# Three images' remainders in one prefix tile, and one rounding of activations moved from GpSimd to VectorE, in an eight-core vision-tower kernel

## The chip, the cores and the metric

The program runs on the eight cores of one Trainium2 chip. Each core has the engines TensorE (PE; its weight loads are PEld), VectorE (DVE), ScalarE (ACT), GpSimd (POOL) and SyncE (SP, which only issues DMA here). The metric is the device time of the slowest core in microseconds, as a median over runs. A change of this kernel is told from none when it is about 2% of the time (19 us) or more.

## The reference

64 images of 196 patches go through two transformer layers of width 192 with 12 heads. What the change touches is the first layer's embedding and its linear attention, which keeps a running sum over the tokens before:

```python
tokens = einsum('npd,hd->nph', patches, W) + b          # 64 x 196 patches of 768 pixels
x_norm = rmsnorm(layernorm(tokens), ln_w); latent = silu(x_norm @ w_comp)
q, k, v = split(latent @ w_qkv)
q = rope(rmsnorm(q, qn_w)); k = rope(rmsnorm(k, kn_w)); q_f = elu(q) + 1; k_f = elu(k) + 1
kv_input = einsum('blhd,blhe->blhde', k_f, v) * gate * dt
kv_states = cumsum(kv_input / (df + 1e-08), axis=1) * df    # over the tokens of an image
z_states = cumsum(k_f * dt / (df + 1e-08), axis=1) * df
out = einsum('blhd,blhde->blhe', q_f, kv_states) / sum(q_f * z_states)
```

The feed-forward part of the first layer needs a quantile of the absolute weights (`thresh = quantile(abs(W), sparsity)`). The last layer's feed-forward part rounds its activations: `hq = round(clip(gelu(x1) / a, -8, 7))`, and then multiplies them by rounded weights.

## The kernel before

Each core owns 25 of the 196 token positions, in all 64 images. For the linear attention it also needs, of each image, the sum of k and v products over the positions ahead of its own, up to 171 of them (`PREFIX`), so it computes keys and values for those by itself.

**Phase P** does this. The unit is a tile of 128 tokens, and 171 = 128 + 43 (`SEG`). Before, two images (a pair) make a block of three tiles: the first 128 tokens of one image, the first 128 of the other, and in between a tile with the 43 left of either image, one in rows 0 to 42 and one in rows 64 to 106. There are 32 pairs and so 32 steps (N = 32), 96 tiles. In step n PE embeds tiles (`embed`, L599: pixels are the weights that are loaded, six matrices deep, two passes each in fp32), makes the latent of step n (L728), the keys and values of step n - 1 (`project`, L608) and the sums of step n - 2 (`sum_state`, L628). Nothing is scheduled by a planner: each engine's program is written out in order for a step (`for n, front_, middle, back in steps()`), and semaphores tie the engines.

PE's order in a step: embed tile 1; a count of the quantile search (L639); embed tile 2; `project(n-1)`; embed tile 0 of step n + 1; transpose the normalised tokens (L713); `sum_state(n-2)`; wait for ACT's copy of the transposed tokens; latent (L728). PSUM has two banks for embedded tiles, so PE runs two tiles ahead of DVE's `add_bias` (L1142) at most.

`sum_state` writes one PSUM bank: rows 0 to 63 are the first image of the pair, rows 64 to 127 the second. For each of three groups of four heads (`HG`) it issues four products: image one over the 128 rows of tile 0, image two over the 128 rows of tile 2, image one over rows 0 to 63 of the mixed tile, image two over rows 64 to 127 of it. Each is two passes in the trace.

Beside this runs a binary search for the quantile: ACT counts (L739), PE sums the counts (L639), DVE keeps a bit (L1148, L1150). 31 counts must be made, one at each step's end and one more within every third step (`plan`). In the last steps DVE marks and reduces whole weight arrays (L1256, L1428, L1261), and in step N and after the core's own first tokens are computed (`embed_own`, `own_...`).

At the start (step 1) DVE's `prepare` builds tables from the position tables, and `prepare_search` converts the weights for the search once they are loaded. SP issues nearly all loads, ACT the small ones.

**Phase A** does the attention and feed-forward part for the core's own tokens, five images to a tile (125 rows of 128), two tiles to a couple, seven couples. PE embeds the next couple at the start of a body (L1597). **Phase C** is the last layer with T attention units and L couples of feed-forward; its end is a hand-written `tail()` on each engine. There `whole_hidden` on POOL (L3337, L3338) scales and rounds the activations of couple L - 2; DVE normalises couple L - 1 with L3534, L3542, L3549, which PE's `turn_x` (L3074) waits for.

## Time and profile before

| | us |
|---|---|
| median of three runs | 945.3 |
| lowest run | 944.98 |
| the profiled execution | 944.5 |
| its span on the slowest core (core 0) | 942.7 |
| spans of the eight cores | 930.9 to 942.7 |
| PE busy in the span | 828.9 (88%) |
| DVE, ACT, POOL busy | 632.5, 500.6, 426.1 |

Phase P takes the first 460 us of core 0, phase A goes to about 640 us, and the rest is phases B and C. The page's times are from one execution on the slowest core; "idle before" names how long an engine stood still ahead of an instruction and what ended that.

### The profile page before, as it was taken

What the parts mean: (1) busy time and instruction counts of PE and PEld (TensorE: products, weight loads), DVE (VectorE), ACT (ScalarE), POOL (GpSimd) and SP (SyncE); (2) the same over time, 40 slices, a digit from 0 to 9 for tenths busy, and PEclk for the clock granted to TensorE, in tenths of its full rate; (3) what the DMA queues carried; (4) which work ended last, traced back from release to release, by engine and by line L of the source; (5) the groups of instructions that cost most, each with busy time, mean ns of one, the idle gap of its engine ahead of it and who ended that gap; (6) DMA issues with size and microseconds to landing.
All of it is one profiled execution on the core that took longest, in us unless ns stands there. A gap on an engine that the chain in (4) does not pass through costs nothing. (4 is left out here: it accounts for less than half of the span.)

```text
span 942.7 us, 18908 instructions; the slowest of 8 cores (930.9 to 942.7 us)
## 1 busy us (share of the span) xinstructions
PE 828.9 (88%) x6443; PEld 686.3 (73%) x6443; DVE 632.5 (67%) x2239; ACT 500.6 (53%) x1212; POOL 426.1 (45%) x772
## 2 busy tenths in 40 slices
PE   4898999999999999895579998999978975999984
PEld 4776777778778787674456876877867975889863
DVE  3887787887777788777373575674543775576665
ACT  2677787677887875342333424433317731366662
POOL 2244444554444446356554544644354721124444
PEclk9999999999999999998688999999989987798985
DMA  7522222212222222310100000020006001101101
GB/s 219 163 90 102 101 102 102 100 53 101 102 102 102 102 102 101 118 35 1 34 34 34 2 18 1 3 63 2 1 1 142 26 25 26 29 22 26 33 14 30
DMA packets 28090, 57.94 MB, mean 61 GB/s; under 512 B 10145, under 2 KB 21498, under 8 KB 23930
## 3 DMA queue, kind: packets, MB, share of 16 engines
q1 hardware_dynamic: 26330, 56.38, 19.0%
q8 instruction: 51, 0.84, 0.4%
q10 hardware_dynamic: 1664, 0.36, 0.2%
q14 instruction: 45, 0.37, 0.1%
HBM read 54.20 MB, written 2.53 MB: 60 GB/s over the span
## 5 line engine op out<-in xcount | busy, mean ns | idle before, releaser
L599 PE MATMUL banks<-p_w_tok_centred,a_shared 128*128 128x192 f32 x1152 | 208.2, 334 | 13.5 <-DMA a_shared<-pre_pixels 13.5
L599 PEld LDWEIGHTS banks<-p_w_tok_centred,a_shared 128*128 128x128 f32 x1152 | 194.9, 194 | 32.1 <-DMA a_shared<-pre_pixels 13.8
L1002 POOL TENSOR_TENSOR p_k_rotated<-p_k_rotated,p_r_k 128x576 f32<-128x576 f32 x32 | 37.4, 1170 | 111.5 <-DVE p_r_k L1392 111.5
L608 PE MATMUL banks<-p_w_latent_outputs,p_lat 128*128 128x432 f32 x192 | 79.2, 550 | 9.4 <-DVE p_lat L1304 9.4
L1142 DVE TENSOR_TENSOR p_xc<-banks,p_b_tok_centred 128x192 f32<-128x192 f32 x96 | 33.4, 353 | 76.7 <-PE banks L599 75.5
L739 ACT ACTIVATE p_below<-a_shared,p_trial_key 128x1152 bf16<-128x1152 f32 x64 | 79.7, 1248 | 0.5 <-DVE p_trial_key L1150 0.4
L765 ACT ACTIVATE p_junk<-p_xc 128x192 f32<-128x192 f32 x96 | 34.5, 360 | 60.5 <-DVE p_xc L1142 59.4
L608 PEld LDWEIGHTS banks<-p_w_latent_outputs,p_lat 128*128 128x128 f32 x192 | 36.6, 197 | 35.4 <-issue 23.7
L1025 POOL TENSOR_TENSOR p_k_rotated<-p_k_cos_part,p_k_sin_part 128x576 f32<-128x576 f32 x32 | 45.0, 1407 | 28.7 <-DVE p_k_sin_part L1338 28.7
L628 PE MATMUL banks<-p_v_weighted,p_k_features 128*64 128x68 f32 (+1 forms) x768 | 54.5, 249 | 3.2 <-DVE p_k_features L1328 2.9
L628 PEld LDWEIGHTS banks<-p_v_weighted,p_k_features 128*64 128x64 f32 (+1 forms) x768 | 38.4, 135 | 21.2 <-issue 6.2
L852 ACT ACTIVATE p_xn<-p_xc,p_r_x 128x192 f32<-128x192 f32 x96 | 36.7, 444 | 31.6 <-POOL p_r_x L1020 31.4
L1585 PE MATMUL banks<-a_xf_t,f_w_gu 96*128 96x256 f32 (+1 forms) x224 | 50.7, 371 | 3.0 <-DVE a_gated L2111 2.4
L728 PE MATMUL banks<-p_xn_t,f_w_comp 96*128 96x384 f32 x128 | 49.8, 512 | 2.6 <-ACT p_xn_t L873 2.6
L1585 PEld LDWEIGHTS banks<-a_xf_t,f_w_gu 96*128 96x128 f32 x224 | 39.0, 193 | 8.6 <-DVE a_gated L2111 2.6
L2118 DVE TENSOR_TENSOR a_scores<-banks,f_mask 128x384 f32<-128x384 f32 x52 | 25.3, 549 | 21.3 <-PE banks L1613 21.3
L1338 DVE TENSOR_TENSOR p_k_sin_part<-banks,f_row 128x96 f32<-128x96 f32 x192 | 39.3, 245 | 0.0
L1011 POOL TENSOR_TENSOR p_v_weighted<-p_v_raw,p_gate 128x576 f32<-128x576 f32 x32 | 37.8, 1181 | 2.5
L1401 DVE SCALAR_TENSOR_TENSOR p_gate<-p_gate 128x36 f32<-128x36 f32 x32 | 33.1, 1034 | 3.3
L1019 POOL TENSOR_SCALAR p_r_x<-p_square_sums 128x3 f32<-128x3 f32 x32 | 6.3, 196 | 63.9 <-ACT p_junk L765 63.7
L1335 DVE TENSOR_TENSOR p_k_cos_part<-banks,f_row 128x192 f32<-128x192 f32 x96 | 33.6, 350 | 2.3 <-PE banks L608 2.0
L2421 PE MATMUL banks<-a_shared,b_gelu 128*128 128x193 f32 x156 | 29.7, 350 | 5.5 <-DVE b_h_new L2605 4.5
(528 smaller groups left out, 2108.5 us busy)
## 6 DMA issues: line engine op xcount, KB each, us to landing
a_shared<-pre_pixels SPq DMA_DIRECT2D x31, 1152.0 KB, 5.1
a_pixels<-pixels SPq DMA_DIRECT2D x6, 768.0 KB, 4.6
c_h_in<-h_after_b SPq DMA_DIRECT2D x26, 48.0 KB, 2.3
c_h_res<-h_after_b SPq DMA_DIRECT2D x26, 48.0 KB, 2.2
h_after_b<-b_h_new SPq DMA_DIRECT2D x13, 93.8 KB
a_shared<-pre_pixels SPq DMA_DIRECT2D x3, 384.0 KB, 10.0
a_shared<-q_w SPq DMA_DIRECT2D x2, 576.0 KB, 12.4
c_w<-l_w SPq DMA_DIRECT2D x2, 576.0 KB, 8.1
```

The source lines that it names most:

```text
L599: last = pe.matmul(h_p(n, c), pixels[:, p, k, c * 128:(c + 1) * 128], w_c[:, k, :], start=(k == 0), stop=(k == PIX_T - 1))
L608: pe.matmul(proj_p[:, c, :], lat[:, c * 128:(c + 1) * 128], w_k[:], start=True, stop=True)\
L628: last = pe.matmul(state_p[image, g * 4 * VE:(g + 1) * 4 * VE], k_f[tokens, p, c, 4 * g:4 * g + 4, :].rearrange("p a b -> p (a b)"), v_f[t ...
L728: last = pe.matmul(lat_p, F.w_comp[:, k, :], xn_t[:, k, :], start=(k == 0), stop=(k == KT - 1))
L739: return nc.scalar.activation(below[:, m, :], key[:, m, :], ACT.Sign, bias=trial[:, m:m + 1], scale=-1.0, accum_out=to)
L765: nc.scalar.activation(junk[:, c], xc[:, c, :], ACT.Square, accum_out=ss[:, p, c:c + 1]).then_inc(squared, 1)
L852: nc.scalar.activation(xn[:, c, :], xc[:, c, :], ACT.Copy, scale=r_x[:, p, c:c + 1]).then_inc(xn_ready, 1)
L1002: tt(heads(k_x), heads(k_x), r_k[:].unsqueeze(2).broadcast_to([128, C, DH]), ALU.mult).then_inc(scaled, 1)
L1011: tt(v_f[:, p, :, :, 0:DH].rearrange("p c h e -> p (c h) e"), heads(v_raw), G[4].unsqueeze(2).broadcast_to([128, C, DH]), ALU.mult)
L1025: tt(heads(k_x), heads(k_c), heads(k_s), ALU.add).then_inc(kx_ready, 1)
L1338: last = tt(k_s[:, c, :, a:a + 8], k_heads[:, c, :, b:b + 8], F.row[:, 1 + c, K_SIN + a:K_SIN + a + 8].unsqueeze(1).broadcast_to([128, H, ...
L1585: last = pe.matmul(gu_p[j % 2][:, part * N2:part * N2 + w], w_gu[:, k, part, j * 128:(j + 1) * 128], xf_t[:, k, 0:w], start=(k == 0), stop ...
```

## The change

**Tiles.** 22 images are taken as singles, two from each of 11 pairs; 21 groups are formed of a whole pair and one single image, and one single is left over. A group has four tiles: 128 tokens of each of its three images, and one tile for all three remainders: rows 0 to 42 and 64 to 106 for the pair, the gaps (rows 43 to 63 and 107 to 127, 42 rows) for the single. The tiles (`TILES`) are 21 x 4 + 2 = 86, and are taken three at a time in N = 29 steps (`P_STEPS`); the last step has two. A remainder of 43 doesn't fit a gap of 42: the last key of the images 1, 2 and 3 of each five goes to the three rows that were free in the core's own tiles. `mask`, the position tables and the key weights follow.

**New work.** GpSimd copies the single's remainder into the gaps (`join_remainders`, one copy of 252 elements a partition, and up to three of six elements that keep last keys), one step ahead of that tile's embedding, and PE waits for it. GpSimd makes a second copy of the mixed tile's values in which only the single's rows are not zero (`v_single`). GpSimd also writes the last keys into the own pixels (`put_last_keys`), and PE's embedding of own tiles waits for that in place of the load. The singles' pixels are loaded apart from the pair's. The position tables come in 20 small loads, issued by SP behind the second block (before: three loads issued by ACT).

**Sums.** The order in `sum_state` is now image by image, and only a step whose tiles include a mixed one has sums: 22 of 29 steps (none for steps 1, 5, 9, 13, 17, 21, 25). DVE's `state_kept` takes them out in one or two instructions. Key features and values have three buffers. The search makes its extra count in every other step.

**Last stage.** `whole_hidden(L - 2)` leaves POOL's tail; `hidden(L - 2)` does the same two instructions on DVE, between `stats_between(L)` and `norm_start(L)`.

The core of the diff:

```diff
+def groups_of_three():
+
+    pairs = range(PAIRS_OF_IMAGES)
+    parted = [m for m in pairs if last_key_is_own(2 * m) and last_key_is_own(2 * m + 1)][:PAIRS_OF_IMAGES - GROUPS]
+    single = [i for m in parted for i in (2 * m, 2 * m + 1)]
+    return list(zip([m for m in pairs if m not in parted], single)) + [(single[-1] // 2, None)], single[-1]
...
+TILES = [tile for m, i in THREES[:-1] for tile in ((2 * m,), (2 * m + 1,), (i,), (2 * m, 2 * m + 1, i))] \
+    + [(ODD_ONE,), (None, ODD_ONE, None)]
+P_STEPS = -(-len(TILES) // PT)
...
-                if n % 3 == 0 and i != HIGH_BITS and i < SEARCHED:
+                if n % 2 and i != HIGH_BITS and i < SEARCHED:
...
             load(sp, F.large_loads, constants)
-            for n in range(2, N + 1):
-                p = (n - 1) % 2
-                if n > 2:
-                    sp.wait_ge(tok_done, PT * (n - 2))
-                sp.dma_start(pixels[:, p], t["pre_pixels"][n - 1]).then_inc(pixels_in[p], 16)
-                if n == 2:
+            for k in range(1, GROUPS + 1):
+                if k > 1:
+                    sp.wait_ge(tok_done, 4 * (k - 1))
+                sp.dma_start(pixels[:, k % 2], t["pre_pixels"][THREES[k][0]]).then_inc(pixels_in[k % 2], 16)
+                if k == 1:
+                    sp.wait_ge(preset, 8)
+                    load(sp, F.table_loads, tables)
+                if k < GROUPS:
+                    load_single(k)
+                if k == 1:
                     load(sp, search_loads, search_constants)
-                if n == 3:
+                if k == 2:
                     load(sp, F.diag_loads, diag_loaded)
                     load(sp, late_loads, late_constants)
+            sp.wait_ge(tok_done, 4 * GROUPS - 1)
...
-                lower, upper = slice(0, 64), slice(64, 128)
-                of_images = ((slice(0, 128), 0, lower, True), (slice(0, 128), 2, upper, True),
-                             (lower, 1, lower, False), (upper, 1, upper, False))
+                b, c = (n - 1) % 3, rest_slot(n)
                 for g in range(HG):
-                    for tokens, c, image, first in of_images:
-                        last = pe.matmul(state_p[image, g * 4 * VE:(g + 1) * 4 * VE],
-                                         k_f[tokens, p, c, 4 * g:4 * g + 4, :].rearrange("p a b -> p (a b)"),
-                                         v_f[tokens, p, c, 4 * g:4 * g + 4, :].rearrange("p a b -> p (a b)"),
-                                         start=first, stop=not first)
+                    heads = slice(4 * g, 4 * g + 4)
+                    for image, place, alone, of, slot in parts_of_state(n):
+                        half = slice(64 * (image % 2), 64 * (image % 2) + 64)
+                        to = state_p[half, alone * ST + g * 4 * VE:alone * ST + (g + 1) * 4 * VE]
+                        pe.matmul(to, k_f[:, (of - 1) % 3, slot, heads, :].rearrange("p a b -> p (a b)"),
+                                  v_f[:, (of - 1) % 3, slot, heads, :].rearrange("p a b -> p (a b)"), start=True, stop=False)
+                        if place == 2:
+                            tokens, values = slice(0, 128), v_single[:, (sums_until(n) - 1) % 2, heads, :]
+                        else:
+                            tokens = slice(64 * place, 64 * place + SEG - last_key_is_own(image))
+                            values = v_f[tokens, b, c, heads, :]
+                        last = pe.matmul(to, k_f[tokens, b, c, heads, :].rearrange("p a b -> p (a b)"),
+                                         values.rearrange("p a b -> p (a b)"), start=False, stop=True)
...
+            def join_remainders(k):
+
+                def keep_last(image, of):
+                    tile, local = image // PER_TILE, image % PER_TILE
+                    if last_key_is_own(image):
+                        at = N_LAST * tile + local - WITH_LAST_KEY[0]
+                        nc.gpsimd.tensor_copy(own.last_keys[:, :, at:at + 1], of)
+
+                m, i = THREES[k]
+                pool.wait_ge(pixels_in[k % 2], 16 * (k // 2 + 1))
+                if k == 0:
+                    pool.wait_ge(first_block_in[1], 16)
+                if i is None:
+                    keep_last(ODD_ONE, pixels[:, k % 2, :, 192 + SEG - 1:192 + SEG])
+                    return
+                keep_last(2 * m, pixels[:, k % 2, :, 128 + SEG - 1:128 + SEG])
+                keep_last(2 * m + 1, pixels[:, k % 2, :, 192 + SEG - 1:192 + SEG])
+                pool.wait_ge(single_in[k % 2], 16 * (k // 2 + 1))
+                at = 0 if i % 2 else 128
+                keep_last(i, single_pixels[:, k % 2, :, at + SEG - 1:at + SEG])
+                nc.gpsimd.tensor_copy(
+                    pixels[:, k % 2, :, 128:256].rearrange("p k (h n) -> p k h n", h=2)[:, :, :, SEG:],
+                    single_pixels[:, k % 2, :, at:at + SEG - 1].rearrange("p k (h n) -> p k h n", h=2)).then_inc(rest_ready, 1)
...
+                    last = nc.gpsimd.tensor_copy(v_f[:, b, :, :, DH], key_w)
+                    if rest_slot(m) is not None:
+                        link(last)
+                        last = ts(v_single[:, (sums_until(m) - 1) % 2], v_f[:, b, rest_slot(m)],
+                                  F.of_single[:, 0:1], 0.0, ALU.mult, ALU.add)
+                    last.then_inc(vf_ready, 1)
...
-                pe.wait_ge(own.pixels_in[m - 1], 16)
+                pe.wait_ge(own.last_keys_in, m)
...
-                whole_hidden(L - 2)
...
+            def hidden(n):
+
+                p = (n - 1) % 2
+                dve.wait_ge(clipped, n * 2)
+                dve.wait_ge(down_done, n - 2)
+                dve.wait_ge(hq_ready, n - 1)
+                f_front.begin(dve)
+                f_front.link(dve, ts(g[:, p], g[:, p], means[:, 3:4], ROUND, ALU.mult, ALU.add))
+                ts(hq[:, p], g[:, p], 1.0, -ROUND, ALU.mult, ALU.add).then_inc(hq_ready, 1)
...
                 stats_between(L)
+                hidden(L - 2)
                 norm_start(L)
```

Where instructions move, the program's order shows it. On PE, before, one step of phase P from the transposes of one step to those of the next (`L628` are the sums, all over pairs of images):

```order
L713 MATMUL banks<-a_ident,p_xn 96x128 x6
L628 MATMUL banks<-p_v_weighted,p_k_features 64x68 x12
L728 MATMUL banks<-p_xn_t,f_w_comp 128x384 x2
L599 MATMUL banks<-p_w_tok_centred,a_shared 128x192 x6
L639 MATMUL banks<-p_counts,p_ones_rounded 128x2
L599 MATMUL banks<-p_w_tok_centred,a_shared 128x192 x6
L608 MATMUL banks<-p_w_latent_outputs,p_lat 128x432 x3
```

After, the same stretch in a step that has sums (`L756` is a product over an image's 128 rows, `L763` one over its rows of the mixed tile; `p_v_weighted_of_single_image` is the masked copy):

```order
L846 MATMUL banks<-a_ident,p_xn 96x128 x6
L756 MATMUL banks<-p_v_weighted,a_h_all 64x68
L763 MATMUL banks<-p_v_weighted,a_h_all 64x68
L756 MATMUL banks<-p_v_weighted,a_h_all 64x68
L763 MATMUL banks<-p_v_weighted,a_h_all 64x68
L756 MATMUL banks<-p_v_weighted,a_h_all 64x68
L763 MATMUL banks<-p_v_weighted_of_single_image,a_h_all 64x68
L756 MATMUL banks<-p_v_weighted,a_h_all 64x68
```

What moved: the twelve products in a row that alternated two images have become eighteen, each image's whole tile and its part of the mixed tile in turn (the rows shown are those of one group of heads and the start of the next). The same stretch in a step without a mixed tile:

```order
L846 MATMUL banks<-a_ident,p_xn 96x128 x6
L861 MATMUL banks<-p_xn_t,f_w_comp 128x384 x2
L724 MATMUL banks<-p_w_tok_centred,a_pixels 128x192 x6
L772 MATMUL banks<-p_counts,p_ones_rounded 128x2
L724 MATMUL banks<-p_w_tok_centred,a_shared 128x192 x6
L733 MATMUL banks<-p_w_latent_outputs,p_lat 128x432 x3
```

Here the latent follows the transposes with nothing between. On SP at the start, before:

```order
L574 DMA a_shared<-pre_pixels 128x2304
L561 DMA p_rank<-sparsity 128x1
L561 DMA a_shared<-q_w 128x1152 x2
L574 DMA a_shared<-pre_pixels 128x2304
```

and after (the rows are the first loads behind the second block, and then what was there before):

```order
L685 DMA a_shared<-pre_pixels 128x2304
L663 DMA f_rope_cs<-rope 125x64
L663 DMA f_rope_cs<-rope 3x32 x2
L663 DMA f_position<-position 125x2
...
L663 DMA f_last_key_there<-valid 3x1
L672 DMA a_pixels<-pre_pixels 128x6x192
L663 DMA p_rank<-sparsity 128x1
L663 DMA a_shared<-q_w 128x1152 x2
L685 DMA a_shared<-pre_pixels 128x2304
```

What moved: 20 loads of tables, and the single image's pixels, now stand ahead of the search's weights. On DVE in the tail of phase C, before:

```order
L3565 BN_STATS c_f_stats<-c_h_mid 128x6
L3568 BN_AGGR c_f_mv<-c_f_stats 128x2
L99 ISA
L3534 TENSOR_SCALAR c_f_y<-c_h_mid,c_f_mv,c_f_r 128x192
L3542 TENSOR_SCALAR c_f_y<-c_f_y 128x192
L3549 TENSOR_SCALAR c_xq<-c_f_y 128x192
```

and after:

```order
L3761 BN_STATS c_f_stats<-c_h_mid 128x6
L3764 BN_AGGR c_f_mv<-c_f_stats 128x2
L154 ISA
L3792 TENSOR_SCALAR c_g<-c_g,c_means 128x1536
L3793 TENSOR_SCALAR c_hq<-c_g 128x1536
L154 ISA
L3730 TENSOR_SCALAR c_f_y<-c_h_mid,c_f_mv,c_f_r 128x192
L3738 TENSOR_SCALAR c_f_y<-c_f_y 128x192
L3745 TENSOR_SCALAR c_xq<-c_f_y 128x192
```

The two instructions on 1536 elements are `hidden(L - 2)`; in POOL's tail the same two no longer stand ahead of `add_rest(L - 3)`.

## Rows read from the trace of the kernel before

**Rows 1.** Busy time of each engine in seven steps of phase P and its end

```profile
core 0: us, PE busy (x) PEld busy (x) DVE busy (x) ACT busy (x) POOL busy (x), PEclk, DMA share, GB/s
297.58:309.56 11.98, 11.98 (x79) 9.65 (x78) 9.11 (x44) 9.99 (x24) 5.69 (x9) 1.00 0.28 98
309.56:321.88 12.32, 12.22 (x80) 9.77 (x79) 9.41 (x47) 9.81 (x23) 5.69 (x10) 1.00 0.27 98
...
59.85:74.98 15.13, 12.38 (x77) 9.72 (x76) 13.13 (x50) 8.77 (x21) 6.92 (x9) 0.94 0.42 152
...
173.59:187.13 13.54, 11.88 (x77) 9.43 (x76) 11.69 (x46) 8.47 (x21) 7.69 (x9) 1.00 0.37 126
...
358.32:371.87 13.55, 12.35 (x78) 9.73 (x77) 11.77 (x44) 6.19 (x17) 8.38 (x10) 1.00 0.34 122
371.87:386.85 14.98, 12.73 (x77) 10.43 (x76) 11.38 (x44) 6.29 (x17) 5.68 (x10) 0.89 0.10 40
386.85:401.41 14.56, 12.96 (x79) 9.84 (x78) 11.94 (x55) 6.53 (x17) 5.68 (x10) 0.99 0.56 189
...
417.19:460.00 42.81, 22.73 (x136) 14.79 (x134) 30.01 (x117) 14.09 (x35) 29.82 (x64) 0.79 0.00 1
```

**Rows 2.** PE in order of time, one ordinary step

```profile
start us, us, engine line op out<-in xcount [idle before <-releaser]
...
310.60 2.11 PE L599 MATMUL banks<-p_w_tok_centred,a_shared 128*128 128x192 f32 x12
...
313.38 1.68 PE L628 MATMUL banks<-p_v_weighted,p_k_features 128*64 128x68 f32 x24
314.99 1.56 PE L728 MATMUL banks<-p_xn_t,f_w_comp 96*128 96x384 f32 x4
```

**Rows 3.** The sums (L628) alone, one of a step's six equal stretches

```profile
core 0: us, PE busy (x) PEld busy (x), PEclk, DMA share, GB/s
...
313.64:313.91 0.27, 0.27 (x7) 0.20 (x4) 1.00 0.00 0
```

**Rows 4.** PE in phase C: 24 passes on two 64-column halves

```profile
890.46 0.89 PE L3022 MATMUL banks<-c_v,c_p_t 128*64 128x34 f32 x24
```

**Rows 5.** PE in step 2, which has no sums

```profile
39.34 1.56 PE L728 MATMUL banks<-p_xn_t,f_w_comp 96*128 96x384 f32 x4 [0.96 <-ACT p_xn_t L873]
```

**Rows 6.** SP and DVE in step 1, in order of time

```profile
3.85 4.87 SPq L561 DMA_DIRECT2D f_w_comp<-w_comp  x1
...
18.66 4.11 SPq L561 DMA_DIRECT2D f_diag<-diag  x8
...
22.85 0.22 DVE L1078 TENSOR_TENSOR f_row<-f_rope_cs,f_qk_w 128x64 f32<-128x64 f32 x1
27.46 2.56 DVE L1106 SCALAR_TENSOR_TENSOR a_shared<-a_shared 128x2304 f32<-128x2304 f32 x1
...
32.72 0.55 DVE L1304 SCALAR_TENSOR_TENSOR p_lat<-p_lat_tanh,banks 128x384 f32<-128x384 f32 x1
```

**Rows 7.** Loads: KB each and median us to landing (first 60 us; whole run)

```profile
a_shared<-q_w SPq DMA_DIRECT2D x2, 576.0 KB, 12.4
...
a_shared<-pre_pixels SPq DMA_DIRECT2D x31, 1152.0 KB, 5.1
```

**Rows 8.** POOL in an ordinary step, in order of time

```profile
316.95 1.17 POOL L1002 TENSOR_TENSOR p_k_rotated<-p_k_rotated,p_r_k 128x576 f32<-128x576 f32 x1 [3.97 <-DVE p_r_k L1392]
...
320.66 0.25 POOL L1013 COPY p_v_weighted<-f_row 128x36 f32<-128x36 f32 x1
321.88 0.20 POOL L1019 TENSOR_SCALAR p_r_x<-p_square_sums 128x3 f32<-128x3 f32 x1 [0.97 <-ACT p_junk L765]
```

**Rows 9.** Phase A: POOL's end of a body and PE's next embedding

```profile
537.95 0.23 POOL L2015 COPY a_shared<-f_row 128x24 f32<-128x24 f32 x1
...
537.46 2.12 PE L1597 MATMUL banks<-f_w_tok,a_pixels 128*128 128x192 f32 x12
```

**Rows 10.** The tail of phase C on POOL, DVE and PE

```profile
917.94 1.54 POOL L3337 TENSOR_SCALAR c_g<-c_g,c_means 128x1536 f32<-128x1536 f32 x1
918.09 3.07 DVE L3534 TENSOR_SCALAR c_f_y<-c_h_mid,c_f_mv,c_f_r 128x192 f32<-128x192 f32 x2 [0.45 <-POOL c_f_r L3329]
...
922.67 0.66 PE L3074 MATMUL banks<-c_ident_h,c_xq 128*96 128x128 bf16 x4 [5.49 <-DVE c_xq L3549]
...
929.13 0.67 DVE L3429 TENSOR_SCALAR c_g<-c_g,c_levels 128x768 f32<-128x768 f32 x1
```

More of the change, by code:

```diff
@@ L68, with last_key_is_own, rest_slot, kind_of @@
 LOW_STEPS = 2
+WITH_LAST_KEY = (1, 2, 3)
+N_LAST = len(WITH_LAST_KEY)
+def last_key_is_own(image):
+    return image % PER_TILE in WITH_LAST_KEY
+def groups_of_three():
[3 more added lines that the diff above has]
+    return list(zip([m for m in pairs if m not in parted], single)) + [(single[-1] // 2, None)], single[-1]
+THREES, ODD_ONE = groups_of_three()
+TILES = [tile for m, i in THREES[:-1] for tile in ((2 * m,), (2 * m + 1,), (i,), (2 * m, 2 * m + 1, i))] \
+    + [(ODD_ONE,), (None, ODD_ONE, None)]
+P_STEPS = -(-len(TILES) // PT)
+def rest_slot(m):
+    return next((c for c, tile in enumerate(TILES[PT * (m - 1):PT * m]) if len(tile) == 3), None)
+def kind_of(m, c):
+    return 1 + (c == rest_slot(m))
+def sums_until(m):
+    return sum(rest_slot(i) is not None for i in range(1, m + 1))
+def parts_of_state(m):
+    tile = TILES[PT * (m - 1) + rest_slot(m)]
+    images = [i for i in tile if i is not None]
+    parts = []
+    for place, image in enumerate(tile):
+        if image is not None:
+            first = TILES.index((image,))
+            parts.append((image, place, len(images) > 1 and image ^ 1 not in images, first // PT + 1, first % PT))
+    return parts
+def step_of_embedding(at):
+    return max(1, at // PT + (at % PT > 0))
 def reuse(eng, done, n, bufs=2):
@@ L255, in __init__, with put_last_keys @@
         self.base_tanhed = sem("a_base_gate_tanh")
+def put_last_keys(pool, own, n):
+    w, p = tiles_of(n), (n - 1) % 2
+    of = own.last_keys[:, :, 2 * N_LAST * (n - 1):2 * N_LAST * (n - 1) + N_LAST * w]
+    to = own.pixels[:, p, :, 0:w * FC].rearrange("p k (c n) -> p k c n", c=w)[:, :, :, FC - N_LAST:]
+    pool.wait_ge(own.pixels_in[p], landed(n, p))
+    pool.tensor_copy(to, of.rearrange("p k (c n) -> p k c n", c=w)).then_inc(own.last_keys_in, 1)
 class Second:
@@ L553, in steps, with there, embedded, columns @@
                 yield n, n <= N, 1 <= n - 1 <= N, 1 <= n - 2
+        def there(n, c):
+            return PT * (n - 1) + c < len(TILES)
+        def embedded(n):
+            return min(PT * n, len(TILES))
+        def columns(k, j):
+            m, i = THREES[k]
+            if j == 2:
+                return single_pixels[:, k % 2, :, 64 * (i % 2):64 * (i % 2) + 128]
+            at = (0, 256, None, 128)[j] if i is not None else (256, 128)[j]
+            return pixels[:, k % 2, :, at:at + 128]
         block = ctx.enter_context(nc.Block())
@@ L691, in _ @@
                 if n == N + 1:
[L692 removed]
+                    pe.wait_ge(xc_ready, embedded(N))
                     transpose_own(1)
@@ L760, in square @@
             def square(n, c):
+                if not there(n, c):
+                    return
                 p = (n - 1) % 2
@@ L990, in _ @@
                 steps_p.begin(pool)
+                for k in range(GROUPS + 1):
+                    if n == max(1, step_of_embedding(4 * k + 3) - 1) or k == GROUPS and n == N - 1:
+                        join_remainders(k)
                 if n == N:
+                    put_last_keys(nc.gpsimd, own, 1)
                     own_preset()
+                if n == N + 1:
+                    put_last_keys(nc.gpsimd, own, 2)
                 if n == N + 2:
@@ L1032, in _ @@
                     own_values()
+                    put_last_keys(nc.gpsimd, own, 3)
         @block.vector
@@ L1139, in add_bias @@
             def add_bias(n, c):
+                if not there(n, c):
+                    return
                 dve.wait_ge(tok_done, PT * (n - 1) + c + 1)
@@ L2025, in body @@
                     ln1_scales(n)
+                if s0 and s0[0] < COUPLES:
+                    put_last_keys(nc.gpsimd, own, s0[0] + 1)
             def ln1_scales(n):
```

169 lines of the change are left out of this document (115 added, 54 removed).

## The prediction

> **What bounds the kernel now.** I read the busy time by stage first. An ordinary step of phase P lasts 12.0 us and PE is busy in all of it, DVE for 9.1, ACT for 8.7 to 10.0, POOL for 5.7 [rows 1]. So phase P is bound by PE, and a step's price is the sum of its matmuls, in time from one start to the next: an embedded tile is 2.0 us (310.60 to 312.6, where the transposes follow), the sums 1.6 (313.38 to 314.99) [rows 2]. A step with a count within lasts 12.3 [rows 1]. Some steps are longer because of DVE's extra work: in the one from 59.85 PE is busy for 12.4 of 15.1 us, from 371.87 for 12.7 of 15.0, from 386.85 for 13.0 of 14.6 [rows 1]. There PE has slack. In the 42.8 us from 417.19 to the end of phase P nothing is full: PE is busy for 22.7, POOL and DVE for 30 [rows 1]; it is a chain of waits.
>
> **What the steps give.** Three ordinary steps go: 3 x 12.0 = 36.0 us gained. The last step lacks a tile: 2.0 us gained. Step 30 before ended the search and step 32 embedded the own tokens; now these are adjacent, and PE's 1.6 idle us at the former [rows 1] are filled by the latter: 1.8 gained (nothing to 2.3). The search makes two more counts within a step, at 0.3 each: 0.6 lost.
>
> **What the sums cost.** This is the term that decides. The number of products doesn't change: 32 x 12 = 384 before, 21 x 18 + 6 = 384 now. If a product cost the same, a step with 18 would take 1.68 / 12 x 18 = 2.5 us in place of 1.7. But look at how the 1.6 us are made up [rows 3]: six stretches of 0.27 us, each with four weight loads, that is two products of two passes. A stretch is either the two images' products over 128 rows or the two over 64 rows. Where nothing alternates between 128 and 64 rows, 24 passes of the same width on two halves take 0.89 us as a row, 0.82 from start to start [rows 4]: 0.07 for a pair of passes, one on either half. So two pairs are 0.14 of a stretch, and the other 0.13 comes with the change from one row size to the other: a stretch can't begin until the one before it has run out.
>
> Now the order per group of heads is image by image: 128 rows, 42 rows, 128, 42, 128, 128, and the next group begins with 128. These are four changes in a group, twelve in a step and one at its end where six were, and the passes of one image have no partner on the other half. Thirteen stretches: nine of two passes (0.27 each, since two pairs and two single passes start at the same pace) and the first alone, two of six passes (0.27 + 4 x 0.06 = 0.50) and the last of four (0.38). With the first counted among the short ones that is 10 x 0.27 + 2 x 0.50 + 0.38 = 4.1; where the single image lies on the other half than the next product, the two may overlap. I take **4.0 us**, between 2.5 (changes are free) and 4.3 (36 passes x 0.07 + 13 x 0.13 = 4.2, and a little). That is +2.4 a step, and 21 tiles have three images: 21 x 2.4 = 50.4 us lost. The last mixed tile has one image: six stretches, 1.6 as before.
>
> The Trainium skill, "TensorEngine Tiling (Array Packing)", section Key Properties, says the same as a rule: tiles of one mode can load and multiply in parallel, but changing the mode, not just the tile, drains the engine. It has no part in the price above. It speaks against this order; by it 4.0 holds, and a reader who counts products alone comes to 2.5.
>
> Seven steps have no sums (those of tiles of steps 1, 5, ... 25). The 1.6 us go, but the sums cover ACT's copy of the transposed tokens: in step 2, without sums, PE idles 0.96 ahead of the latent [rows 5]. So 0.65 a step is gained, 4.6 in all.
>
> Where DVE holds the step, PE's slack takes part of the 2.4: the idle PE time of five such steps is 2.7, 1.7, 1.2, 2.2 and 1.6 [rows 1], 9.5 in all. Three in four such steps have sums, so 7 gained back (0 to 9.5).
>
> **The start.** The tables now stand on SP ahead of the search's weights. DVE used the first of them at 22.85 [rows 6]. A group of 8 small loads took SP 4.1 us, 0.5 each [rows 6]; 20 of them take 10. One more pixel load stands ahead of w_comp, whose issue was already held up for 4.9 us [rows 6], some 2 us more. So tables are issued from 12 to 22 and land near 24.5 if the queue is empty by then: DVE is 2 us late. Then the search's weights: issued at 24 to 26 where it was 11 to 13, 1.15 MB behind 0.6 MB of the single's pixels, which at some 300 GB/s (1152 KB in 5.1 less a start [rows 7]) is about 32. DVE began on them at 27.46 and had 5.3 us of work to 32.72, where the latent follows [rows 6]. I expect that at 37.4: **4.7 us lost**. Ends: 1 (weights land by 28) and 9 (12.4 us to landing as before [rows 7]). PE's fourth tile is now the mixed one and needs no second block, which gives nothing: DVE is what comes last.
>
> **GpSimd.** `join_remainders` stands where POOL idles 4.0 us ahead of L1002 [rows 8]. Its copies are 252 and 3 x 6 elements; a copy of 36 took 0.25 and 576 elements in a product 1.17 [rows 8], so 0.9 to 1.6 us, hidden. If that cover went, each microsecond would delay the rotated keys. The masked copy is about 0.9 ahead of L1019, where POOL idled 0.97 [rows 8]: hidden in the steps. At the end of phase P it isn't: POOL's chain carries two masked copies and two small ones, 1.7 lost; PE's slack there hides half of one sum: 1.2 gained. SP's queue has one load more per group and the same wait.
>
> **Phase A.** The embedding of a couple now waits for `put_last_keys`, which stands at the end of POOL's body. POOL ended at 538.17 and PE began at 537.46 [rows 9]; with a copy of 0.25 and a signal PE begins at 538.5, 1.0 late. The same for the next two, 0.3 for the one at 500.01: four couples, **3.4 us lost**. Behind that wait stand the scores, for which DVE waits. 0 if these waits absorb it.
>
> **The last tail.** L3534 took 3.07 us for two instructions while POOL ran L3337 and the instruction after it; PE's transposes waited to 922.67 [rows 10]. Without them on POOL these take 0.7 to 1.2, and the rounding 0.4 where it took 1.0: they start 2.6 earlier. DVE's `hidden` takes 2 x 1.2 (a clip of 768 elements took 0.67 [rows 10]) and ends near 923.7, when PE ends its three doubles and needs it. L - 1 and L follow 2.3 earlier: **2.3 gained** (from 0.5 lost to 2.7).
>
> **The sum.** -36.0 - 2.0 - 1.8 + 0.6 + 50.4 - 4.6 - 7.0 + 4.7 + 1.7 - 1.2 + 3.4 - 2.3 = +5.9 us on the profiled 944.5, 950.4; that execution lay 0.8 below the median, so 951 to be compared with 945.3. **Forecast: 951 us, no difference that 2% can tell. Chance 0.7** with its own range of 936 to 962 from the ends above.
>
> **Rival 1, faster.** A change of row size is nearly free when single products follow each other (the gaps of rows 3 would come from the pairs). Then a step with sums costs +0.85, 21 x 1.55 = 33 less; PE's slack absorbs less, 5 back: 951 - 28 = 923 us. For it: the count of products is equal, and I infer the 0.13 from two rows of different phases. Against: the stretches are even, at both changes. Chance 0.2.
>
> **Rival 2, slower.** The single's pixels come last. In six groups POOL reaches the join about 6.7 us after the load could be issued (tile 4k - 5 embedded, then three more matmul groups to POOL's next step). The pair's block lands in 5.1 [rows 7], the single's half in proportion 2.4 later, 8 to 9. POOL has 4.0 idle us, and behind L1002 the features have some 3 more before the sums. If it landed at 15, each would cost 2.2 us: 13 more, 964. From there on each microsecond costs six. For it: 10 to 12.4 us to landing at the start [rows 7]. Against: DMA is busy for 0.28 in these steps [rows 1]. Chance 0.1: 966 us.
>
> **How the numbers follow.** The range goes from rival 1 to rival 2's near end: 922 to 963. Faster than 926.4 is 0.2, slower than 964.2 is 0.1, and 0.7 lies between.
>
> **What would show it.** In the profile after: sums of 36 passes in a row of 4.0 us (2.5 by rival 1), steps of 14.4 us with them and about 11.4 without, over a phase P that ends near 464. The latent of step 2 at 37 in place of 32.7. PE's wait for POOL at three embeddings of phase A. L3534's pair near 1 us. The forecast fails mostly if the sums' row is off: each 0.1 us in it is 2 us of the whole.

## The result and the profile after

The changed kernel takes **987.1 us** (median of four runs, 974.0 to 1088.9) where the kernel before, in the same rounds, takes 966.4 (945.0 to 1032.8). The ratio is **1.034, interval 1.018 to 1.051**: slower beyond the noise, though the lower end lies just under the 2% that tell a change of this kernel. On the 945.3 that my forecast of 951 goes with, that is about 978, outside the range of 922 to 963. The profiled execution took 974.0 us, 29.5 more than the 944.5 of the one before, and the spans of the slowest core differ as much; my sum said 5.9. In some executions a pair or a die of cores runs at a lower clock for a long stretch, as happens to any kernel here; ratios and times called best leave such executions out, and means over fewer than eight cores leave such cores out.

The first view is that of the cores. Before, the eight spans lay between 930.9 and 942.7. After:

```profile
core 0: 972.3 us, clock 0.910
core 1: 963.8 us, clock 0.920
...
core 4: 954.0 us, clock 0.928
...
core 6: 957.9 us, clock 0.932
```

Eight cores run the same program, and they differ by 18 us, in the order of their clocks nearly. So I split the span at three instructions that both kernels have (DVE's latent of step 2, PE's first transposes of own features in phase A, its first product of phase B) and took the mean over cores; core 0 is the slowest in both kernels:

| us | before, mean | after, mean | difference | core 0: before, after | forecast of the difference |
|---|---|---|---|---|---|
| start, to the latent of step 2 | 34.2 | 43.2 | +9.0 | 32.7, 43.1 | +4.7 |
| phase P from there | 427.2 | 436.7 | +9.5 | 428.6, 444.6 | +0.1 |
| phase A | 248.4 | 255.0 | +6.6 | 249.3, 254.6 | +3.4 |
| phases B and C | 228.4 | 228.0 | -0.5 | 232.1, 229.9 | -2.3 |
| span | 938.2 | 962.9 | +24.6 | 942.7, 972.3 | +5.9 |

The slowest core lies 4.5 us above the mean before and 9.4 after: 5 us more come from the spread alone.

**Phase P.** Busy time by stage, steps of core 0 (compare [rows 1]), and the third of them cut in four:

```profile
core 0: us, PE busy (x) PEld busy (x) DVE busy (x) ACT busy (x) POOL busy (x), PEclk, DMA share, GB/s
201.00:204.26 3.26, 3.26 (x21) 2.71 (x20) 2.00 (x10) 2.09 (x6) 2.56 (x4) 1.00 0.00 0
204.26:208.29 4.03, 4.03 (x38) 3.03 (x37) 3.89 (x26) 1.33 (x4) 1.12 (x3) 0.91 0.89 304
208.29:213.00 4.71, 4.71 (x12) 3.50 (x12) 4.56 (x7) 1.75 (x4) 1.26 (x4) 0.50 0.35 121
213.00:217.71 4.71, 4.71 (x23) 4.19 (x22) 1.40 (x4) 1.01 (x5) 2.04 (x5) 0.85 0.00 0
174.23:186.95 12.72, 11.80 (x61) 9.46 (x60) 11.00 (x51) 9.81 (x23) 7.44 (x14) 1.00 0.35 118
186.95:201.00 14.05, 13.43 (x86) 10.80 (x85) 11.79 (x45) 8.48 (x21) 7.71 (x11) 1.00 0.30 102
201.00:217.71 16.71, 16.71 (x89) 13.43 (x88) 11.85 (x44) 6.18 (x17) 6.98 (x13) 0.80 0.31 107
217.71:231.98 14.27, 14.27 (x91) 11.56 (x90) 9.86 (x45) 10.21 (x24) 6.34 (x13) 1.00 0.06 18
```

A step without sums takes 12.7 where I had said 11.4, steps with them 14.0 to 14.3 where I had said 14.4; but one takes 16.7 at a mean clock of 0.80. The pieces show where: the clock is full until the sums, begins to fall in them and stands at 0.50 behind them, which is the lower of the two levels, 1.2 GHz. PE in order of time through that place (`L756` are an image's 128 rows, `L763` its rows of the mixed tile, `L861` is the latent that took 1.56 in [rows 2]):

```profile
204.26 0.33 PE L756 MATMUL banks<-p_v_weighted,a_h_all 128*64 128x68 f32 x2
204.52 0.33 PE L763 MATMUL banks<-p_v_weighted,a_h_all 43*64 43x68 f32 x2
204.78 0.33 PE L756 MATMUL banks<-p_v_weighted,a_h_all 128*64 128x68 f32 x2
...
208.29 2.93 PE L861 MATMUL banks<-p_xn_t,f_w_comp 96*128 96x384 f32 x4
```

The sums take 208.29 - 204.26 = 4.03 us for 36 passes, and a lone product 0.26 from start to start: both as forecast. What follows runs at half speed. Over all cores, of the steps from the third on, 23 windows stand at 0.80 or 0.81, none to six on a core; 22 of them are steps with sums, and in each of these the clock falls within the last microsecond of the sums, in which PE is shown busy; which of a core's steps it strikes differs from core to core. Adding (1 - clock) x length over the steps gives what the lower clock took from a core: 0 to 3.5 us before, mean 1.3, and **3.3 to 20.4 after, mean 12.1**; core 0 has the 20.4. That is the most that the clock can have cost, since a core doesn't wait for PE in all of that time.

**The start**, SP and DVE (compare [rows 6]):

```profile
17.03 6.02 SPq L663 DMA_DIRECT2D f_rope_cs<-rope  x4
...
27.60 0.20 DVE L1251 TENSOR_REDUCE f_rest_of_single_image<-a_ident 128x2 f32<-128x42 f32 x1 [3.97 <-DMA f_last_key_there<-valid]
...
36.74 0.15 DVE L1286 TENSOR_SCALAR p_rank<-p_rank 128x1 f32<-128x1 f32 x1 [6.60 <-DMA a_shared<-q_w]
...
43.15 0.55 DVE L1493 SCALAR_TENSOR_TENSOR p_lat<-p_lat_tanh,banks 128x384 f32<-128x384 f32 x1
```

The loads go out until 26.45, not 22, four of them taking 6.02 us; DVE waits for the last, and then 6.60 us more for the search's weights, which stand behind them.

**POOL's join**, by line, in the whole kernel (the last part is the idle time ahead of it):

```profile
L1052 POOL COPY a_h_all<-a_pixels 128x6 f32<-128x6 f32 x21 | 4.2, 198 | 16.2 <-DMA a_pixels<-pre_pixels 15.1 <-POOL p_k_rotated L1203 1.1
```

and the single's loads, with KB each and the median us to landing (compare [rows 7]):

```profile
a_pixels<-pre_pixels SPq DMA_DIRECT2D x11, 513.0 KB, 7.8
```

They land after 7.8 us, where I had said 8 to 9, and of the 16.2 us of idle time in this line the one at the start, at 31.0, has 9.8. The other 20 have 6.4 together, at most 1.4 in one, in a place where POOL idled for 4.0 before. So rival 2 is out.

**Phase A**, POOL and PE (compare [rows 9]):

```profile
562.03 0.22 POOL L2210 COPY a_shared<-f_row 128x24 f32<-128x24 f32 x1
562.18 0.21 POOL L322 COPY a_pixels<-a_h_all 128x36 f32<-128x36 f32 x1
562.45 3.90 PE L1792 MATMUL banks<-f_w_tok,a_pixels 128*128 128x192 f32 x12 [0.74 <-POOL a_pixels L322]
```

PE waits 0.74, as I said it would (1.0), and then its twelve passes take 3.90 where they took 2.12. That isn't so behind every such wait: of the 24 on the eight cores (three on each), 12 are followed by passes of 3.7 to 3.9 us, at a mean clock of 0.56 to 0.59, and 12 by passes of 2.2.

**The tail**, DVE and PE (compare [rows 10]):

```profile
950.16 1.21 DVE L3730 TENSOR_SCALAR c_f_y<-c_h_mid,c_f_mv,c_f_r 128x192 f32<-128x192 f32 x2 [0.45 <-POOL c_f_r L3526]
952.22 0.66 PE L3271 MATMUL banks<-c_ident_h,c_xq 128*96 128x128 bf16 x4 [2.97 <-DVE c_xq L3745]
953.17 1.02 DVE L3792 TENSOR_SCALAR c_g<-c_g,c_means 128x1536 f32<-128x1536 f32 x1
```

The pair takes 1.21 in place of 3.07, and PE's wait is 2.97 in place of 5.49.

### The profile page after: what moved, and what is told of

The parts are those of the page before. It is cut to its first block and busy times, and to the rows that moved or that the text cites. A ratio compares the mean times of both kernels' runs of the same rounds, so it can differ in the third digit from the quotient of the medians.

```text
span 972.3 us, 18453 instructions; the slowest of 8 cores (954.0 to 972.3 us)
## 1 busy us (share of the span) xinstructions
PE 848.3 (87%) x6275; PEld 701.2 (72%) x6275; DVE 619.4 (64%) x2137; ACT 483.1 (50%) x1158; POOL 427.9 (44%) x833
## 5 line engine op out<-in xcount | busy, mean ns | idle before, releaser
L724 PEld LDWEIGHTS banks<-p_w_tok_centred,a_shared 128*128 128x128 f32 x780 | 142.9, 207 | 25.6 <-issue 12.4
L724 PE MATMUL banks<-p_w_tok_centred,a_shared 128*128 128x192 f32 x780 | 150.9, 350 | 11.0 <-DMA a_shared<-pre_pixels 11.0
L901 ACT ACTIVATE p_junk<-p_xc 128x192 bf16<-128x192 f32 x86 | 31.2, 363 | 75.7 <-DVE p_xc L1331 74.4
L861 PE MATMUL banks<-p_xn_t,f_w_comp 96*128 96x384 f32 x116 | 54.7, 602 | 16.0 <-ACT p_xn_t L1009 16.0
L756 PE MATMUL banks<-p_v_weighted,a_h_all 128*64 128x68 f32 x384 | 56.2, 248 | 4.0 <-DVE a_h_all L1518 3.6
L756 PEld LDWEIGHTS banks<-p_v_weighted,a_h_all 128*64 128x64 f32 x384 | 33.8, 137 | 17.7 <-issue 4.3
L724 PE MATMUL banks<-p_w_tok_centred,a_pixels 128*128 128x192 f32 x252 | 44.8, 328 | 0.0
L724 PEld LDWEIGHTS banks<-p_w_tok_centred,a_pixels 128*128 128x128 f32 x252 | 41.7, 190 | 4.3 <-issue 2.4
L861 PEld LDWEIGHTS banks<-p_xn_t,f_w_comp 96*128 96x128 f32 x116 | 23.1, 221 | 30.1 <-issue 12.6
L763 PE MATMUL banks<-p_v_weighted,a_h_all 43*64 43x68 f32 (+1 forms) x258 | 42.9, 247 | 0.0
L959 ACT ACTIVATE p_lat_tanh<-banks 128x384 f32<-128x384 f32 x29 | 14.1, 486 | 56.8 <-PE banks L861 56.8
```

The source lines that it names most:

```text
L724: last = pe.matmul(h_p(n, c), of[:, k, :], w_c[:, k, :], start=(k == 0), stop=(k == PIX_T - 1))
L756: pe.matmul(to, k_f[:, (of - 1) % 3, slot, heads, :].rearrange("p a b -> p (a b)"), v_f[:, (of - 1) % 3, slot, heads, :].rearrange("p a b ...
L763: last = pe.matmul(to, k_f[tokens, b, c, heads, :].rearrange("p a b -> p (a b)"), values.rearrange("p a b -> p (a b)"), start=False, stop= ...
L861: last = pe.matmul(lat_p, F.w_comp[:, k, :], xn_t[:, k, :], start=(k == 0), stop=(k == KT - 1))
L901: nc.scalar.activation(junk[:, c], xc[:, c, :], ACT.Square, accum_out=ss[:, p, c:c + 1]).then_inc(squared, 1)
```

## The experiments

**What the order of the products costs, and what pulls the clock down.** Two theories: the alternation of row sizes lowers the clock (1), or something else does, such as the steps without sums (2). First the changed kernel with its products sorted:

```diff
-                    for image, place, alone, of, slot in parts_of_state(n):
-                        pe.matmul(..., start=True, stop=False)       # 128 rows
-                        last = pe.matmul(..., start=False, stop=True)
+                    ... whole.append(...) or parts.append(...)
+                for i, (to, keys, values, side) in enumerate(whole + parts):
+                    last = pe.matmul(..., start=side not in begun, stop=...)
```

> The changed kernel with the sums' products in another order: the twelve products over 128 rows first, then the six over the 42 or 43 rows of the pair's parts, so two changes of row size a step instead of thirteen. Nothing else is changed. The price of a change as predicted (0.13 us) gives sums between 1.5 us (36 passes on alternating halves at 0.035, two changes) and 2.8 (36 passes at 0.07, two changes) where they took 4.0; I take 2.0. 21 steps give 42 us, of which 6 were slack. Theory 1 (the granted clock falls because of the sums' alternation, and costs about 18 us over phase P): the windows at 0.80 disappear too, 974 - 36 - 18 = 920 us. Theory 2 (the clock falls for another reason, such as the waits of steps without sums): they stay, 938 us. If changes of size were free: no difference.

Measured: 932.1 at best, ratio to before **0.985** (0.971 to 0.998). The products need `start` only once per half of the partitions: the Trainium skill, "PSUM — Partial Sum Buffer", section The four PSUM rules, says that a first matmul clears the written-bits of the whole bank on the partitions it writes, and that a later one without the flag overwrites where the bit is clear; no trace here shows the bits. Core 0 in order of time:

```profile
287.73 0.45 PE L765 MATMUL banks<-p_v_weighted,a_h_all 128*64 128x68 f32 x6
...
288.94 0.57 PE L765 MATMUL banks<-p_v_weighted,a_h_all 43*64 43x68 f32 x12
289.44 1.56 PE L864 MATMUL banks<-p_xn_t,f_w_comp 96*128 96x384 f32 x4
```

The same 36 passes take 1.71 us. Phase P from the latent of step 2 is 402.9 (mean of six cores) where it was 436.7, and the steps lose 4.9 us to the clock, not 12.1; not one of these cores has a window at 0.80 (the two left out, 4 and 5, ran at 0.81 from 175 to 334, through sums and all else). What the six still lose isn't at the sums: their falls begin 8 us or more behind them, most of them in or behind a wait of PE of 1.4 to 3.1 us. Between theories the time (932) lies nearer to theory 2's 938 than to 920, but the windows are theory 1's. Now the order alone, in the kernel before, both ways (`b_sorted` also sets `start` and `stop` once per half, as above):

```diff
-                for g in range(HG):
-                    for tokens, c, image, first in of_images:
+                for xs in (of_images[:2], of_images[2:]):           # b_sorted
+                  for g in range(HG):
+                    for tokens, c, image, first in xs:
+                    for tokens, c, image, first in [of_images[i] for i in (0, 2, 1, 3)]:   # b_by_image
```

> The kernel before, and only the order of its sums changed: the six products over 128 rows first, then the six over 64 rows, two changes of row size a step instead of six. By the price of 0.13 us a change, the 1.6 us of a step's sums become 24 x 0.035 + 2 x 0.13 = 1.1, 0.5 less in 31 steps, of which DVE-bound steps keep a few: 12 us faster, 933. If the changes are free (rival 1 of the prediction): no difference, 945.

> The kernel before, and only the order of its sums changed: image by image (128 rows, 64 rows, 128 rows, 64 rows in each group of heads), so twelve stretches of one product where six of two were. At 0.26 us a stretch, which single products took in the changed kernel, the sums take 3.1 us instead of 1.6: 1.5 x 32 = 48, less 7 of slack, about 41 us slower, 986. Theory 1 (the alternation also makes the granted clock fall): windows of steps at 0.80 to 0.9 appear and the time is above that, 1000 or more. Theory 2 (the falls have another cause, the steps without sums or the wait for the rotated keys): the clock stays at 1.00 in the ordinary steps and the time is 986. If changes of size were free: 945.

Measured: `b_sorted` 950.5 at best (one execution) against 944.7, mean over cores 942 against 938 to 940: no gain. `b_by_image` ratio **1.043** (1.027 to 1.059), 986.5 at best. PE in `b_sorted`, core 0:

```profile
302.23 1.08 PE L629 MATMUL banks<-p_v_weighted,p_k_features 128*64 128x68 f32 x24
303.26 1.56 PE L729 MATMUL banks<-p_xn_t,f_w_comp 96*128 96x384 f32 x4
...
307.20 0.24 PE L640 MATMUL banks<-p_counts,p_ones_rounded 128*128 128x2 f32 x1 [0.43 <-DVE f_state L1409]
```

and in `b_by_image`, core 0:

```profile
308.38 3.20 PE L628 MATMUL banks<-p_v_weighted,p_k_features 128*64 128x68 f32 x24
311.51 1.56 PE L728 MATMUL banks<-p_xn_t,f_w_comp 96*128 96x384 f32 x4
```

The sums take 1.03 and 3.13 us for the same 24 passes, 1.61 before: (1.61 - 1.03) / 4 = 0.145 a change, and (3.13 - 1.61) / 6 = 0.25 where a change also parts the two halves' pairs. The sizes were right. But in `b_sorted` the 0.58 us turn into PE's wait for DVE, which still takes the last sums out ahead of the count: the step stays at 12.06. The kernel before was within half a microsecond of a second bound. In `b_by_image` phase P is 41 us longer (468.4 on the mean of six cores, 427.2 before), theory 2's number; but the steps lose 7.3 us to the clock (1.3 before), with windows at 0.80 on three of the six cores, which is theory 1's sign: about 35 of the 41 are the sums' length, where I had said 41, and about 6 at most the clock. Each of the 21 falls on these cores, from the third step on, begins within 0.4 us of the end of a step's sums, all but one with no wait of PE in the 8 us before: the alternation alone, without any step lacking sums, brings falls.

**The control.** The changed kernel's tiles and steps, and sums as long as its own without their changes: sorted as in `a_sorted`, with the twelve products over 128 rows made three times (against `a_sorted`, cut):

```diff
+                for again in range(2):
+                    begun = set()
+                    for i, (to, keys, values, side) in enumerate(whole):
+                        pe.matmul(to, ..., start=side not in begun, stop=...)
```

> The changed kernel with its sums sorted by row size, and the twelve products over 128 rows of each step made three times in place of once (the first two times are written over, so the output is the same): 1.71 + 2 x 1.21 = 4.1 us of sums, as long as the 4.03 us of the changed kernel, but without its thirteen changes of row size. It tells what makes the granted clock fall. If it is the alternation: the steps lose as little clock as with the sums sorted (1.7 to 7.1 us over phase P's steps on an undisturbed core, mean 4.9; changed kernel 3.3 to 20.4, mean 12.1), no window of a step at 0.80, and the mean over cores is 8 us below the changed kernel's 963 to 969: 955 to 960, slowest core 963. If it is the length of the step's sums or the steps without sums between them: windows at 0.80 as in the changed kernel, mean 965, slowest core 975.

```profile
core 0: us, PE busy (x) PEld busy (x) DVE busy (x) ACT busy (x) POOL busy (x), PEclk, DMA share, GB/s
...
311.40:315.25 3.85, 3.85 (x85) 3.71 (x84) 3.71 (x27) 3.39 (x7) 0.63 (x3) 1.00 0.85 307
311.40:325.54 14.14, 14.14 (x139) 12.21 (x138) 10.21 (x46) 8.70 (x22) 6.65 (x14) 1.00 0.37 127
```

Measured: 959.1 at best (one execution), mean over cores 949.8. The sums take 3.85 us and the clock is 1.00 in them and behind them, with the same pixels landing beside them (DMA share 0.85; 0.89 in the row of the fall). No window of a step stands at 0.80 on any of the eight cores; the steps lose 0 to 3.3 us, mean 0.8. The four experiments below that leave the sums' order alone, `a_start`, `a_late_tables`, `a_keys` and `a_tail_undone`, have 14, 8, 23 and 18 windows at 0.80 or 0.81. **It is the alternation, not the length, the steps without sums or the transfers.** One thing isn't told apart: the control also has 84 passes in its 3.85 us where the alternating sums have 36 in 4.03, so the clock may answer to the changes themselves or to the few passes that they leave room for. The control also gives the price that I had forecast: phase P takes 424.9, and with 0.18 x 21 = 3.8 for the shorter sums 428.7, where 427.2 + 0.1 was my sum. In time, then, the falls cost 436.7 - 428.7 = 8.0 us on the mean core.

A dose between, sorted within each group of heads (six changes; against `a_sorted`):

```diff
-                whole, parts = [], []
                 for g in range(HG):
+                    whole, parts = [], []
...
+                    products += whole + parts
```

> The changed kernel with its sums sorted within each group of heads: eight passes over 128 rows and then four over the pair's parts, three times, so six changes of row size a step where it had thirteen and the sorted one has two. At 0.13 a change: 1.71 + 4 x 0.13 = 2.2 us of sums (4.03 and 1.71). Phase P's steps and the time should lie by the sums' length between the two, a fifth of the way from the sorted kernel's 932 to the changed one's 974: 940. If the granted clock falls in proportion to the changes, the steps lose 6 to 7 us of clock (mean 4.9 sorted, 12.1 changed).

```profile
312.30 0.45 PE L767 MATMUL banks<-p_v_weighted,a_h_all 128*64 128x68 f32 x6
...
314.59 1.56 PE L866 MATMUL banks<-p_xn_t,f_w_comp 96*128 96x384 f32 x4
```

Measured: 935.4 at best, four executions within 2 us. The sums take 2.29 us, as expected, but the steps lose 4.0 us to the clock, no more than sorted (4.9). As there, none of these falls is at the sums. So falls at the sums don't grow in proportion to the changes: with 2.3 us of alternation they are absent, with 3.1 and 4.0 they come. Where between that begins is open.

**The start.** First half of the table loads on ScalarE, the weights ahead of the rest:

```diff
             act.wait_ge(preset, 9)
+            load(act, F.table_loads[:10], tables)
...
+                    load(sp, search_loads, search_constants)
-                    load(sp, F.table_loads, tables)
+                    load(sp, F.table_loads[10:], tables)
```

> The changed kernel with its start alone altered: the first ten of the 20 small table loads are issued by ScalarE, which idles from 7.9 to 13.9 us, and the search's weights stand ahead of the other ten on SP. The tables should be there near 22 to 24 instead of 27.6, the weights near 28 instead of 36.7, and the latent of step 2, at 43.15, should come at 34 to 36. If the start is what costs the 10.4 us that the step-2 latent came late, the time falls by 8 us, 966. If a later wait takes its place (the second step's pixels, the rotated keys), by 0 to 3.

Measured: 974.0 at best, ratio 1.028 (1.018 to 1.038); the latent of step 2 on the mean at 40.2, 3.0 earlier. ScalarE and PE of core 3:

```profile
12.35 3.64 ACTq L663 DMA_DIRECT2D f_rope_cs<-rope  x4
...
17.52 0.36 ACT L901 ACTIVATE p_junk<-p_xc 128x192 bf16<-128x192 f32 x1
17.71 4.18 PE L723 MATMUL banks<-p_w_tok_centred,a_shared 128*128 128x192 f32 x12 [3.92 <-ACT p_ones_rounded L876]
```

The loads hold ScalarE's table load and first square until 17.5 (13.9 on core 0 of the changed kernel), and part of what was gained behind is lost in front. Then nothing moved to another queue, the weights still ahead of the tables on SP, and the waits put late:

```diff
-                if n == 2:
-                    powers()
                     nc.scalar.activation(lat_tanh[:], lat_p, ...)
+                if n == 2:
+                    powers()
...
+                    if n == 2:
+                        prepare_rows()      # the wait for the tables and the rows, behind step 2's latent
```

> The changed kernel with its start altered in another way: the search's weights stand ahead of the 20 table loads on SP, and the instructions that wait for the tables come later on both engines, the rotation rows on DVE behind the latent of step 2, the powers on ScalarE behind that step's tanh. ScalarE issues nothing more. If the 10.4 us of the start are the tables' way ahead of the weights and DVE's wait for them (idle 3.97, then 6.60 us for the weights), the latent of step 2 should come at 33 to 35 on core 0 (43.15 after, 32.72 before), and the rest of the kernel stays: 965 us, a mean over cores 8 to 10 us lower. If the small loads' issue itself is the cost, wherever it stands, the latent of step 2 is early and the next step is late by as much: second scales of tokens at 42 or later (44.89 after, 34.46 before), time 972.

Core 0:

```profile
33.77 0.55 DVE L1494 SCALAR_TENSOR_TENSOR p_lat<-p_lat_tanh,banks 128x384 f32<-128x384 f32 x1
```

Measured: 959.5 at best, ratio to before 1.016 (1.005 to 1.028), mean over cores 950 to 952 where the changed kernel has 963 to 969. The latent comes at 34.7 on the mean, 8.5 earlier, 0.5 from the kernel before. The loads still go out until 30.9; nobody waits for them.

**Phase A.** The last keys are written earlier in GpSimd's body, and no longer at its end:

```diff
+                if s0 and s0[0] < COUPLES:
+                    put_last_keys(nc.gpsimd, own, s0[0] + 1)
                 if s1:
                     n, p = s1
                     w = tiles_of(n)
                     pool.wait_ge(base_tanhed, n)
...
-                if s0 and s0[0] < COUPLES:
-                    put_last_keys(nc.gpsimd, own, s0[0] + 1)
```

> The changed kernel with put_last_keys of phase A moved ahead of the gate's last steps and the values' products in GpSimd's body, some 3 us earlier, so that PE's embedding never waits for it. Phase A took 254.6 us (own transposes to the first product of phase B) where it took 248.4 before, of which 2.2 are PE's idle time ahead of three embeddings, and clock lost 2.9 more. Theory 1 (the wait, and the lower clock behind it): phase A 248 to 249 again, with 12.4 of clock lost in place of 15.3, and the time 6 us lower. Theory 2 (only the idle time comes back): 252.4.

Core 2:

```profile
588.58 2.12 PE L1792 MATMUL banks<-f_w_tok,a_pixels 128*128 128x192 f32 x12
```

Measured: 964.7 at best, ratio 1.021 (1.005 to 1.036). No embedding waits, the passes take 2.12 again, and phase A is 249.1 on the mean of six cores (255.0 after, 248.4 before): theory 1. Three waits of 0.7 had cost 6.

**The tail.** The rounding goes back to GpSimd:

```diff
                 factors(L - 1)
+                whole_hidden(L - 2)
                 add_rest(L - 3, f_hb[:, 1])
...
-                hidden(L - 2)
```

> The changed kernel with the last stage as it was: the fifth couple's two rounding instructions back in GpSimd's tail, ahead of add_rest(L - 3), and none on DVE. From the last group of 24 products with the probabilities (at 944.72) to the first of the last six down products (at 966.20) it was 21.5 us, and 24.0 before. I expect 24.0 again, so 2.5 us slower, which the whole time can hardly tell. If the tail were bound elsewhere it would stay at 21.5.

```profile
938.49 3.07 DVE L3731 TENSOR_SCALAR c_f_y<-c_h_mid,c_f_mv,c_f_r 128x192 f32<-128x192 f32 x2 [0.45 <-POOL c_f_r L3526]
```

Measured: the stretch is 23.9 to 24.0 us on all eight cores, 20.8 to 21.5 with the change: 2.5 to 3.2 gained, and the whole time (ratio 1.038, 1.021 to 1.054) can't tell.

**Three edits at once**, `a_sorted`, `a_late_tables` and `a_keys`:

> The changed kernel with three edits at once: the sums sorted by row size (as in the run of that alone), the tables late, and the last keys early. Sorted sums alone gave 932 us at best and a mean over cores of 926; less 9 for the start and 6 for phase A, 911 as a mean, and 918 us for the slowest core: 2.8% below the kernel before (945). If the late tables or the last keys only move a wait, 926 to 932.

Measured: 916.1 at best, ratio to before **0.971** (0.959 to 0.984), mean over cores 909 to 916. Start 34.6, phase P 402.8, phase A 248.2 (this without the two cores of lower clock), as in the runs one by one. It beats both kernels, the one before by 2.9% (1.6 to 4.1). As `b_sorted` gained nothing, the sorted order alone is no gain: it pays only with the new tiles.

## Why the prediction was wrong

**What bounds the kernel, and the steps:** right in sum, not one by one. On core 4, whose ordinary steps keep the full clock, steps with sums last 13.5 to 14.5 us (14.4 forecast), those without 12.5 to 12.7 (11.4 forecast; PE idles 0.9 in them), and four together 54.3 to 54.8, where 3 x 14.4 + 11.4 = 54.6 was forecast.

**What the sums cost:** right in size, 4.03 us for 4.0; rival 1 (changes are free, 2.5) is out. The Trainium skill, "TensorEngine Tiling (Array Packing)", section Key Properties, says that changing the mode drains the engine, and three orders of the same products agree: 1.03, 1.61 and 3.13 us for two, six and twelve changes.

**The step that failed** is the sum over phase P, "What the sums cost" taken as time at the full clock. I priced a drain as a pause and not as what it does to the clock that follows. The clock took up to 12.1 us from the mean core's steps and up to 20.4 from the slowest's, in time 8.0 of the 9.4 us by which phase P missed on the mean; `a_dense` without falls ends 1.4 from my number. In [rows 1] it stands at 0.94 and 0.89 in two steps in which PE idled, and I read these only as slack. They showed that the clock moves in phase P, but not this size: no fall of the kernel before is at its sums. The Trainium skill, "TensorE: Matmul & The Clock Gate", section A second HAM failure mode: psum-queue depth-cycling, tells of a kernel whose small idles between groups of matmuls made the clock swing between its levels. The trace agrees in that the clock swings between the levels, but it shows no idles: PE is shown busy for 4.03 of 4.03 us in the sums, and the clock stands at 0.50 behind them.

**The time is that of the slowest core.** I added up one core's path. The falls strike cores unequally, so the slowest lies 9.4 above the mean, 4.5 before: 4.9 us that no term of mine had.

**The start** was mis-sized: 4.7, with ends of 1 and 9; it is 10.4 on core 0 and 9.0 on the mean. The mechanism was right, but I let the tables go out by 22 and they went until 26.5, and I had the weights land 5 us too early.

**Phase A** was mis-sized: 3.4, measured 6.6. There were three waits of 0.74, 2.2 us, where I had 1.0 three times and 0.3 once. The clock had no term: in phase A it takes up to 15.6 us from the mean core and took 12.0 before, and `a_keys`, without the waits, gets back both.

**The tail** was right: 2.3 forecast, 2.5 on core 0. That phases B and C together gain only 0.5 on the mean of cores is unexplained; single cores scatter from 225 to 232 us there in both kernels. Rival 2's mechanism isn't in the trace.

From the forecast's +5.9 to +29.5: phase P 9.4, start 4.3, phase A 3.2, phases B and C 1.8, the slowest core above the mean 4.9; together 23.6.

## What to carry to other kernels

Sort TensorE's small products by row size before counting them: the order of the same 36 passes is worth 2.3 us in 4. Price every drain or short wait on a full TensorE twice, once as time and once as what it may do to the clock behind it, and on several cores look at the spread, since the slowest decides. Where twenty small loads are needed, neither queue tried here took them for nothing: put the wait for them late rather than the loads elsewhere.

## What the hardware showed that I had not expected

- The granted clock fell to 0.50 (1.2 GHz) behind sums that alternated row sizes for 3.1 to 4.0 us, with PE shown busy throughout, and not behind dense ones of 3.85 us nor behind alternating ones of 2.29.
- A wait of 0.74 us ahead of an embedding was followed by passes of 3.7 to 3.9 us in 12 of 24 cases, by 2.2 in the others; without the waits they took 2.12.
- Sixty-four-column products on the two halves ran close together within one row size: 24 passes over 128 rows took 1.21 us, twelve over 42 or 43 rows 0.50, where 36 alternating ones took 4.03.
- Issuing four small loads of 21 or 43 rows took SP 6.02 us, and ScalarE 3.64, while large loads were out; three small loads of the same table just before took SP 1.11. Why isn't shown.
